# Decoder layer on one core: cross-attention sums inverted later in the group, four output buffers, maxima on six banks, and a reordered output projection

## The diff under test

In cross-attention the inversion of group i-2 moves from the first quarter of group i (after its second maximum) to the end of the last quarter. The buffer of the values, oX, gets four slots in place of two, so that the copy of group i waits for the store of group i-4. The score pairs of the first five heads go round banks 0-1, 2-3 and 4-5, and TensorE may be two pairs further ahead of the maxima. In the output projection VectorE quantises batch b+1 before it takes the peak of batch b.

```diff
+START_AT = tuple((0, 2, 4)[n % 3] for n in range(2 * LEAD))
...
-        oX = cX(F32, 2, T)
+        oX = cX(F32, 4, T)
...
-                    store_group(i - 3, (r + 1) % 2)
+                    store_group(i - 3, (r + 1) % 4)
...
-            def score_pair(h, r, hs, u):
-
-                if not (isinstance(h, int) and h == 0 and u == 0):
-                    pe.wait_ge(S("sX_red"), h * 2 + u)
+            def score_pair(h, r, hs, u, at=0, free=0):
+
+                if not (isinstance(h, int) and h * 2 + u <= free):
+                    pe.wait_ge(S("sX_red"), h * 2 + u - free)
                 for t in (2 * u, 2 * u + 1):
-                    last = mm(bank[:, t % 2, :], Qs[:, r, hs, P * t:P * t + P], Ks[:, r, hs, :], start=True, stop=True)
+                    last = mm(bank[:, at + t % 2, :], Qs[:, r, hs, P * t:P * t + P], Ks[:, r, hs, :], start=True, stop=True)
...
-                    score_pair(h, h // G, h % G, u)
+                    score_pair(h, h // G, h % G, u, START_AT[h * 2 + u], 2)
...
-            def values_out(i, par):
+            def values_out(i, r):
 
                 act.wait_ge(S("pvX_mm"), i + 1)
-                if not (isinstance(i, int) and i < 2):
-                    act.wait_ge(S(f"oX_stored{par}"), i * 8 - 8 * par)
-                A(oX[:, par, :], bank[:, 6, :], ACT.Copy).then_inc(S("oX_evac"), 1)
+                if not (isinstance(i, int) and i < 4):
+                    act.wait_ge(S(f"oX_stored{r % 2}"), (i - 2) * 8 - 8 * (r % 2))
+                A(oX[:, r, :], bank[:, 6, :], ACT.Copy).then_inc(S("oX_evac"), 1)
...
+            def peak_y(b, par):
+                dve.wait_ge(S("y_evac"), b * NT + 8 + NT)
+                amax(stats[:, bass.ds(b, 1)], yH[:, par], AX.XY).then_inc(S("y_peak"), 1)
+
             def quantise_o(b, par):
                 dve.wait_ge(S(f"oH_in{par}"), b * 8 + 16 - 8 * par)
+                if not is_batch(b, 0):
+                    dve.wait_ge(S("ob_ready"), b)
                 V.tensor_scalar(o8H, oH[:, par].rearrange("p a b -> p (a b)"), fac[:, C_O:C_O + 1], FLOOR,
                                 ALU.mult, ALU.add).then_inc(S("o8_done"), 1)
                 dve.wait_ge(S("o8_done"), b + 3)
                 V.tensor_copy(obH[:, par].rearrange("p a b -> p (a b)"), o8H).then_inc(S("ob_ready"), 1)
-                dve.wait_ge(S("y_evac"), b * NT + 8 + NT)
-                amax(stats[:, bass.ds(b, 1)], yH[:, par], AX.XY).then_inc(S("y_peak"), 1)
-            batches(dve, quantise_o)
+                if not is_batch(b, 0):
+                    peak_y(b - 1, 1 - par)
+            through(dve, quantise_o)
+            peak_y(NB - 1, 1)
...
-                V.tensor_reduce(mxX[:, mp, hs, 2 * u:2 * u + 2], bank[:, 0:2, :], AX.X, ALU.max).then_inc(S("sX_red"), 1)
+                V.tensor_reduce(mxX[:, mp, hs, 2 * u:2 * u + 2], bank[:, at:at + 2, :], AX.X, ALU.max).then_inc(S("sX_red"), 1)
...
-                        if (c, u) == (0, 1) and not (isinstance(i, int) and i < 2):
+                        if (c, u) == (3, 1) and not (isinstance(i, int) and i < 2):
                             invert(i - 2)
```

More of the change, by code:

```diff
@@ L593, in load_v, with store_group @@
                 sp.dma_start(vX[:, par], at4(v_scr, i)).then_inc(S(f"vX_in{par}"), 16)
-            def store_group(i, par):
+            def store_group(i, r):
                 sp.wait_ge(S("oX_ready"), i + 1)
@@ L598, in store_group @@
                 dst = oT_scr[i] if isinstance(i, int) else oT_scr[bass.ds(i, 1)].rearrange("a p t -> (a p) t")
-                sp.dma_start(dst, oX[:, par]).then_inc(S(f"oX_stored{par}"), 16)
+                sp.dma_start(dst, oX[:, r]).then_inc(S(f"oX_stored{r % 2}"), 16)
             def group_of(scr, i):
@@ L668, in _ @@
             for i in (GROUPS - 3, GROUPS - 2, GROUPS - 1):
-                store_group(i, i % 2)
+                store_group(i, i % 4)
             for par in (0, 1):
@@ L765, in _, with divide @@
             barrier(pool, 9)
-            def divide(i, par):
+            def divide(i, r):
+                par = r % 2
                 pool.wait_ge(S(f"rec_in{par}"), (i * 8 + 16 - 8 * par) * G)
@@ L770, in divide @@
                 hold(pool)
[L771 to L774, removed]
+                nc.gpsimd.tensor_tensor(oX[:, r, :], oX[:, r, :], recB[:, par, :], ALU.mult).then_inc(S("oX_ready"), 1)
+            with pool.Fori(0, GROUPS // 4 - 1) as j:
+                for r in range(4):
+                    divide(j * 4 + r, r)
+            for i in (GROUPS - 4, GROUPS - 3):
+                divide(i, i % 4)
             barrier(pool, 10)
@@ L1280, in group @@
                     if c == 0 and not (isinstance(i, int) and i < 2):
-                        values_out(i - 2, r)
+                        values_out(i - 2, (r + 2) % 4)
                     if c == 2 and not (isinstance(i, int) and i == 0):
-                        sums_out(i - 1, 1 - r)
+                        sums_out(i - 1, (r + 1) % 2)
                     if c == NT - 1 and not (isinstance(i, int) and i == GROUPS - 1):
-                        max_turned(i + 1, 1 - r)
+                        max_turned(i + 1, (r + 1) % 2)
                     for a in (0, 1):
                         act.wait_ge(S("sT_mm"), i * 8 + 2 * c + a + 1)
-                        A(eT[:, r, 2 * a:2 * a + 2, c, :], bank[:, 2 + 2 * a:4 + 2 * a, :], ACT.Exp,
+                        A(eT[:, r % 2, 2 * a:2 * a + 2, c, :], bank[:, 2 + 2 * a:4 + 2 * a, :], ACT.Exp,
                           scale=XSCALE / HALF ** 2).then_inc(S("eX_done"), 1)
             max_turned(0, 0)
-            for i in range(2):
+            for i in range(4):
                 group(i, i)
[L1293 to L1298, removed]
+            with act.Fori(1, GROUPS // 4 - 1) as j:
+                for r in range(4):
+                    group(j * 4 + r, r)
+            for i in range(GROUPS - 4, GROUPS):
+                group(i, i % 4)
+            values_out(GROUPS - 2, 2)
             sums_out(GROUPS - 1, 1)
-            values_out(GROUPS - 1, 1)
+            values_out(GROUPS - 1, 3)
             barrier(act, 10)
@@ L1653, in _, with max_pair @@
             slots = nmp.rearrange("p t (g x) -> p t g x", g=G)
-            def max_pair(h, mp, hs, u):
+            def max_pair(h, mp, hs, u, at=0):
                 dve.wait_ge(S("sX_mm"), h * 2 + u + 1)
-                V.tensor_reduce(mxX[:, mp, hs, 2 * u:2 * u + 2], bank[:, 0:2, :], AX.X, ALU.max).then_inc(S("sX_red"), 1)
+                V.tensor_reduce(mxX[:, mp, hs, 2 * u:2 * u + 2], bank[:, at:at + 2, :], AX.X, ALU.max).then_inc(S("sX_red"), 1)
             def split_max(i, mp, first, second):
@@ L1712, in _ @@
                 for u in (0, 1):
-                    max_pair(h, h // G, h % G, u)
+                    max_pair(h, h // G, h % G, u, START_AT[h * 2 + u])
             group(0, 0)
@@ L1727, in _ @@
                 dve.wait_ge(S("oX_ready"), i)
-                V.tensor_tensor(oX[:, i % 2, :], oX[:, i % 2, :], sumS[:, i % 2, :], ALU.mult).then_inc(S("oX_ready"), 1)
+                V.tensor_tensor(oX[:, i % 4, :], oX[:, i % 4, :], sumS[:, i % 2, :], ALU.mult).then_inc(S("oX_ready"), 1)
             barrier(dve, 10)
```

## The computation

```python
def fq_floor(x):
    s = exp2(ceil(log2(max(abs(x)) / 127)))
    return clip(floor(x / s), -128, 127) * s

out = fq_floor(fq_floor(out) @ fq_round(w_out))          # self-attention's output projection
x = layernorm(x + out)
...
attn = einsum('bhqd,bhkd->bhqk', q, k) * 32 ** -0.5      # cross-attention
attn = softmax(clip(attn, -1e4, 1e4), axis=-1)
o = einsum('bhqk,bhkd->bqhd', attn, v)
x = layernorm(x + o.reshape(B, N, 512) @ Wo + bo)
...                                                      # then a feed-forward block
```

## Baseline

| what | value |
|---|---|
| time, median of 3 runs | 3699.03 us (3693.9 to 3699.72) |
| profiled execution: time, span | 3686.1 us, 3684.1 us |
| busy: TensorE, VectorE, ScalarE, GpSimd | 75%, 69%, 40%, 4% |
| VectorE idle before the inversion (L1687), until the sums come in | 175.2 us, 30 times, 7.7 at most |
| ScalarE idle before the values' copy (L1272), until a store is done | 163.2 us, 28 times |
| first and last start of the 30 inversions | 2110.8 and 2862.7 us |
| granted clock, 2090 to 2116 us | 1.00 |
| granted clock, five stretches of 100 us from 2300 to 2800 us | 0.88, 0.86, 0.83, 0.84, 0.88 |
| first ten maxima, from 2041.07 us | 1.22 us each, 1.13 us idle before most |
| starts of the first and the last of 8 quantisations (L1606) | 1550.0 and 1668.1 us |

### Profiler output for the unedited kernel

How to read it: one execution, slowest core, us unless ns; L and a number is a source line. 1 busy time by engine, 2 the same in 40 slices (tenths; PEclk the granted TensorE clock), 3 DMA queues, 4 the chain that set the end, 5 groups by cost and what they waited for, 6 DMA issues and landing times. The chain is left out here.

```text
span 3684.1 us, 46619 instructions
## 1 busy us (share of the span) xinstructions
PE 2770.5 (75%) x13113; PEld 1055.1 (29%) x13160; DVE 2544.9 (69%) x4626; ACT 1455.5 (40%) x2397; POOL 143.2 (4%) x146
## 2 busy tenths in 40 slices
PE   1189999677775666556999677777777965999998
PEld 1134322111113334323444111111111333444443
DVE  6877799998997999743555565656556686455444
ACT  0000444499998999611222233333333101212221
POOL 0000333000000000000000000000000000000000
PEclk7599999555558999977999788888889977999999
DMA  5221231333324444354553322222223631001000
GB/s 200 73 91 46 92 117 76 110 125 121 121 106 130 137 145 148 126 194 164 193 183 130 89 76 64 73 68 65 76 62 117 229 124 32 23 23 36 33 23 23
DMA packets 209163, 374.66 MB, mean 102 GB/s; under 512 B 33689, under 2 KB 119705, under 8 KB 196625
## 3 DMA queue, kind: packets, MB, share of 16 engines
q1 hardware_dynamic: 204832, 356.46, 29.3%
q10 hardware_dynamic: 4208, 16.78, 1.2%
HBM read 217.48 MB, written 155.68 MB: 101 GB/s over the span
## 5 line engine op out<-in xcount | busy, mean ns | idle before, releaser
L1344 DVE TENSOR_REDUCE stats<-bank 128x1024 f32 (+1 forms) x352 | 408.0, 1216 | 64.8 <-PE bank L806 32.0
L1201 ACT ACTIVATE arena<-arena,scale 128x512 bf16<-128x512 int8 x512 | 408.2, 810 | 53.4 <-DVE arena L1539 53.4
L1657 DVE TENSOR_REDUCE arena<-bank 128x2 f32<-128x1024 f32 x256 | 311.7, 1218 | 148.8 <-PE bank L976 141.4
L866 PE MATMUL bank<-arena 64*128 64x512 bf16 x512 | 306.5, 605 | 104.8 <-DVE arena L1532 66.6
L1220 ACT ACTIVATE arena<-arena,scale 128x512 f32<-128x512 int8 x512 | 367.0, 802 | 12.9 <-DMA arena<-dq_scr 12.9
L1532 DVE CUSTOM_DVE_ANT_0 arena<-bank,arena,fac 128x512 int8<-128x512 f32 x512 | 349.6, 746 | 23.6 <-PE bank L866 11.4
L1288 ACT ACTIVATE arena<-bank 128x1024 f32<-128x1024 f32 x256 | 248.0, 1022 | 282.5 <-PE bank L992 282.5
L1020 PE MATMUL bank<-arena 128*32 128x512 f32 x2048 | 295.7, 657 | 0.0
L806 PE MATMUL bank<-arena 128*128 128x512 bf16 x1001 | 242.8, 384 | 62.7 <-DVE arena L1474 52.4
L1322 ACT ACTIVATE arena<-bank,arena,fac 128x512 f32<-128x512 f32 x128 | 99.5, 777 | 456.5 <-PE bank L1144 456.5
L976 PE MATMUL bank<-arena 128*128 128x512 f16 x512 | 180.3, 439 | 100.5 <-DVE arena L1657 86.7
(11 more groups left out here) (191 smaller groups left out, 3558.3 us busy)
## 6 DMA issues: line engine op xcount, KB each, us to landing
dq_scr<-arena SPq DMA_DIRECT2D x128, 256.0 KB, 2.0
arena<-dq_scr SPq DMA_DIRECT2D x128, 256.0 KB, 2.8
arena<-half_scr SPq DMA_DIRECT2D x256, 128.0 KB, 2.8
qkv_scr<-arena SPq DMA_DIRECT2D x8, 3072.0 KB, 9.7
arena<-in_x SPq DMA_DIRECT2D x16, 1024.0 KB, 7.1
arena<-qkv_scr SPq DMA_DIRECT2D x128, 128.0 KB, 2.2
o_scr<-arena SPq DMA_DIRECT2D x64, 256.0 KB, 3.0
arena<-o_scr SPq DMA_DIRECT2D x8, 2048.0 KB, 9.2
```

What stands on the lines that cost most here:

```text
L866: return mm(dst, qE[r, h // 2, P * t:P * t + P], kE[r, h // 2, :], start=True, stop=True)
L1201: last = A(e_dump[:, NT * (h % 2) + t, :], dq8[:, h % 4, t, :], ACT.Exp, bias=negm_b[:, par, c:c + 1], scale=scale[:, S_DOTS:S_DOTS + 1], ...
L1344: return V.tensor_reduce(dst, src, ax, ALU.max, apply_absolute_value=True)
L1657: V.tensor_reduce(mxX[:, mp, hs, 2 * u:2 * u + 2], bank[:, 0:2, :], AX.X, ALU.max).then_inc(S("sX_red"), 1)
```

## Expected

In cross-attention nothing was taken as full: each group stalls on two round trips through memory. Savings of 180 + 10 + 6 - 4 = 192 us gave 3507 us, with 3478 to 3558 us as the range.

## Measured

Faster: a run takes 6.5% less time than it did.

| | before | after |
|---|---|---|
| median time | 3696.47 us (3693.9 to 3699.72, 4 runs) | 3454.45 us (3451.9 to 3458.72, 4 runs) |
| ratio, 95% interval | | 0.9346 (0.933 to 0.9362) |
| profiled execution: time, span | 3686.1, 3684.1 us | 3458.7, 3456.9 us |

The lines of the changed kernel that answer to the earlier trace rows come first: the timeline of one group of cross-attention. The columns are start, duration, engine, line, operation, tiles, count, and idle time before it with what ended it.

What follows compares the result with a forecast made beforehand.

Steps and rivals of the forecast that it cites:

- both stalls of a cross-attention group: Cross-attention: ScalarE's 6.42 us wait for a store and VectorE's 6.48 us wait for sums should both go.
- the period of a group without stalls: Cross-attention: a group falls from 25.9 us to 19.7 us, saving 6.2 x 29 = 180 us.
- the limit: Output projection: the load queued behind the store that waits for the peak keeps the loop at 16.9 us a batch.
- The 6 us: Output projection: only the last batch gains from the new order of VectorE's work, about 6 us.
- The stretch of the first ten maxima: Start of cross-attention: six banks take 1.13 us of idle from nine of the first ten maxima, 10 us.
- The late inversion was to cost 4 us: End of cross-attention: group 29's late inversion, its store, load and division may cost about 4 us.

## Afterwards

### Why the prediction was right in its mechanism and too small in its size

**The main cause is that both stalls of a cross-attention group went; either one left in place keeps a good part of the loss.** In each of about 30 groups ScalarE had waited for the store of an old output buffer and VectorE for the sums to be inverted. With both gone the 31 groups take 576.7 us in place of 790.9, that is 214 of the 227 us that the profiled executions differ by. Put back alone, either wait holds the group: with two output buffers again the kernel took 3563.3 us, with the inversion early again 3682.7 us, against 3454.5 us for the change and 3703.2 us for the kernel before. The four buffers by themselves gain the groups nothing (26.0 us a group with the early inversion, 25.5 before); with the late inversion in place they are worth 109 us. With two buffers the late inversion takes 140 us off, some 16 of them from the parts outside the groups; with four it is worth 228 us. So the inversion is the larger part, and its full worth needs the buffers.

**The term that was mis-sized is the period of a group without stalls.** The prediction took 19.7 us, "a little above" the 19.2 us of the second group of the kernel before, and so 6.2 x 29 = 180 us. The period was 18.6 us on average (576.7 / 31), 18.53 in the group shown with the result: (25.93 - 18.60) x 29 = 212.6 us, close to the 214.2 us measured over all 31. This term is 34 us too small, nearly all of the 35 us that lie between the 192 forecast and the 227 of the profiled executions. Two things made the forecast period too long. The second group was not a group at the full clock: it lasts from 2081.28 to 2100.46, and the prediction had looked at the clock from 2090 on. The first part of it, in the windows of the kernel before, has a granted clock of 0.87:

```profile
2081.30:2090.00 8.70, 8.39 (x48) 1.93 (x46) 6.45 (x7) 4.45 (x5) 0.00 (x0) 0.87 0.58 135
2090.00:2100.50 10.50, 9.41 (x66) 2.37 (x63) 8.91 (x14) 4.41 (x6) 0.00 (x0) 1.00 0.05 15
```

Matmuls were busy 17.80 us in that group, 17.42 us in a steady group of the changed kernel at 1.00. The changed kernel's own second group took 19.2 us too, at a clock of 0.94, and its third 18.4 us at 1.00. And the half microsecond added on top rested on no row.

**What the clock was worth.** A stalled group costs twice: TensorE stands, and comes back at the lower of its two levels (1.2 and 2.4 GHz). With the inversion early again, after 5.49 us without work, a pair of matmuls took 1.04 us against 0.60 us. The granted clock of that kernel just ahead of the stall and just behind it:

```profile
2227.00:2228.60 1.60, 1.60 (x11) 0.26 (x10) 0.00 (x0) 0.51 (x1) 0.00 (x0) 1.00 0.95 312
2234.00:2236.50 2.50, 2.41 (x12) 0.59 (x15) 2.23 (x4) 0.00 (x0) 0.34 (x1) 0.50 0.00 0
```

Over the 31 groups matmul time fell from 606.9 to 534.4 us with the granted clock going from 0.86 to 0.99; these 73 us are a third of the gain, and the prediction had no term of its own for them. The Trainium skill's page "TensorE: Matmul & The Clock Gate" describes such a pattern under "HAM oscillation — how this bites in real kernels": bursts of matmuls parted by waits for transfers, each burst starting at the low clock. The trace agrees, 0.86 with the stalls and 0.99 without.

**In the output projection the limit was called rightly, the gain at the wrong end.** The new order of VectorE could have run the peak beside TensorE, but the load of the batch after next stays in the queue behind the store that waits for the peak. Forecast were 16.9 us a batch; measured were quantisations 16.8 to 17.0 us apart from the third batch on. With the load moved ahead of the store, and nothing else, the stage shrank from 129.6 to 77.9 us in the one run of it. The 6 us were forecast for the last batch, and 5.7 us were won, but at the first two: the second one's load has landed when VectorE comes to it, and it now quantises that batch right behind the first, without a wait.

```profile
1554.00 2.35 DVE L1616 TENSOR_SCALAR arena<-arena,fac 128x4096 int8<-128x4096 f32 x1 [8.24 <-DMA arena<-o_scr]
...
1558.82 2.35 DVE L1616 TENSOR_SCALAR arena<-arena,fac 128x4096 int8<-128x4096 f32 x1
...
1581.35 2.35 DVE L1616 TENSOR_SCALAR arena<-arena,fac 128x4096 int8<-128x4096 f32 x1 [9.92 <-DMA arena<-o_scr]
```

From the first quantisation to the third it is 27.4 us in place of 33.1; from the third to the last batch's peak it is 99.9 us in place of 99.8. So the size of this term came out by luck.

The load takes 9.2 us to land, with a 1 MB store issued 0.9 us ahead of it. By the fit of the Trainium skill's page "DMA: Bandwidth & Descriptors" (section "Anatomy of one DMA", 2.0 us and bytes over 436 GB/s, given there for transfers that GpSimd issues) 3 MB taken as one transfer would be an estimated 9.2 us, and the measured 9.2 us agrees. That the store makes the load this long is not shown: with the load moved ahead, a load that left with no store just ahead of it took 9.0 us, beside the end of another load.

**The two small terms.** The stretch of the first ten maxima, now on six banks, got 10.7 us shorter, 10 were forecast; no run took this part out alone. The late inversion was to cost 4 us at the end of cross-attention; that stretch got 1.2 us shorter. The late inversion of group 29 came between VectorE's last clips without a wait of its own, and what was left of the chain behind it was 0.86 us in which VectorE waited for GpSimd's last division.

**What stays open.** The profiled executions differ by 227 us and the medians by 242. The profiled execution of before was itself 10 us quicker than its median, and its mean granted clock was 0.850, against 0.841 to 0.848 in nine other runs of that kernel, which took 3695.4 to 3710.3 us. So the missing 15 us may be clock; that is not shown, since none of those runs was traced.

### What to carry to other kernels

When two engines wait side by side for round trips, the wait that ends last is not the whole price: removing one leaves the other, so cost them as a pair and look for what stands behind each. Size a loop without stalls on a stretch whose clock is at the full level all through, and price a stall as the idle time of the bottleneck engine plus its matmuls at the lower level. Before reordering an engine's work, follow the queue that feeds it: a load that needs nothing can be held by the store in front of it.

### What the runs showed of the hardware that was not expected

Two waits of equal length had quite different prices. ScalarE's wait of 5.8 us a group (two buffers, late inversion) made a group 22.0 us long, VectorE's of 6.1 us (four buffers, early inversion) 26.0 us, against 18.6 us without either. Behind the first TensorE stood some 3 us and its granted clock over the groups was 0.95; behind the second it stood some 5.5 us and the clock was 0.86. The matmul time of the same instructions was 564 and 606 us, 534 without stalls.
